# Two fused layers in fp32 split products: last down products bank by bank, first projection row tile by row tile

## The diff under test

In MLP 0 the down products of the last block's last three chunks are issued in another order: row tiles 0 and 1 first, each over its three chunks, then 2, then 3. Each bank has a semaphore of its own, on which VectorE waits to take it. The norm of the next stage's first batch is interleaved on VectorE with taking banks 0 and 1, and on GpSimd with their gamma and residual. The residual rows of tiles 2 and 3 of that block are loaded into act32, as soon as all of ul is written. The loads of the last block are all issued ahead of its stores. In attention 1 the first batch projects both column parts of row tile 0, then both of row tile 1; ScalarE takes them in that order. VectorE makes the low part of the out weights one iteration later. In MLP 1 the last two chunks of down products of the last block run bank by bank, and VectorE takes each bank as it is done.

```diff
--- before.py
+++ after.py
@@ -1484,7 +1484,8 @@
         y_bias, y_gamma, y_ready = sem("y_bias"), sem("y_gamma"), sem("y_ready")
 
 
-        last_gamma, last_ready = sem("last_gamma"), sem("last_ready")
+        last_loaded = [sem(f"last_loaded{i}") for i in range(TB)]
+        last_down, last_gamma, last_ready = [sem(f"last_down{t}") for t in range(TT)], sem("last_gamma"), sem("last_ready")
         TAKEN = 4
         NEXT_AT = {6: 0, 7: 1, 8: 2, 9: 3}
         EARLY = 3
@@ -1511,6 +1512,11 @@
                         for i in range(2):
                             sp.dma_start(gamma[:, i, :], scratch["gamma"][bass.ds(b.value() * 2 + i, 1), GAMMA2 * C:(GAMMA2 + 1) * C]
                                          .partition_broadcast(P).rearrange("p a c -> p (a c)")).then_inc(gamma_loaded, 16)
+                    if b.value() == NB - 1 and t >= TB:
+                        sp.wait_ge(ul_ready, NB * NJ)
+                        sp.dma_start(act32[:, t - TB, :], scratch["x1"][bass.ds((b.value() * TT + t) * P, P), :])\
+                          .then_inc(last_loaded[t - TB], 16)
+                        return
                     wait(sp, y_ready, b.count(TT, t - 1))
                     sp.dma_start(xres[:, t % 2, :], scratch["x1"][bass.ds((b.value() * TT + t) * P, P), :])\
                       .then_inc(res_loaded[t % 2], 16)
@@ -1545,12 +1551,16 @@
                 def body(b):
                     if b.value() == NB:
                         load_next_input()
-                    for t in range(TT):
-                        if (b - 1).live(NB):
+                    if b.value() == NB:
+                        for t in range(TT):
+                            back(b - 1, t)
+                        for t in range(TT):
+                            store(b - 1, t)
+                    elif (b - 1).live(NB):
+                        for t in range(TT):
                             back(b - 1, t)
                             if t > 0:
                                 store(b - 1, t - 1)
-                    if (b - 1).live(NB):
                         store(b - 1, TT - 1)
                     for t in range(TT):
                         if (b + 1).live(NB):
@@ -1568,9 +1578,15 @@
                     dense.roots(pool, b)
 
                 def residual(b, t):
+                    scale(b, t)
+                    add(b, t)
+
+                def scale(b, t):
                     pool.wait_ge(gamma_loaded, b.count(32, 32))
                     pool.wait_ge(y_bias, b.count(TT, t + 1))
                     pool.tensor_tensor(y[:, t, :], y[:, t, :], gamma[:, t // TB, :], ALU.mult).then_inc(y_gamma, 1)
+
+                def add(b, t):
                     pool.wait_ge(res_loaded[t % 2], b.count(32, 16 * (t // 2 + 1)))
                     pool.wait_ge(y_gamma, b.count(TT, t + 1))
                     pool.tensor_tensor(y[:, t, :], y[:, t, :], xres[:, t % 2, :], ALU.add).then_inc(y_ready, 1)
@@ -1580,10 +1596,14 @@
 
                 def body(b):
                     for s in range(NJ):
-                        if b.value() == NB and s < TB:
-                            attend.root(pool, At(0, 0), s)
-                        if s == OUT_AT and (b - 1).live(NB):
-                            for t in range(TT if b.value() < NB else TB):
+                        if b.value() == NB and s == 0:
+                            attend.root(pool, At(0, 0), 0)
+                            scale(b - 1, 0)
+                            attend.root(pool, At(0, 0), 1)
+                            add(b - 1, 0)
+                            residual(b - 1, 1)
+                        if s == OUT_AT and (b - 1).live(NB) and b.value() < NB:
+                            for t in range(TT):
                                 residual(b - 1, t)
                         pieces(b + 1, s, roots, ROOT_AT)
 
@@ -1655,14 +1675,27 @@
                                               [w[:, j, :] for w in W2], j == 0, j == NJ - 1)
                     last.then_inc(down_ready, 1)
 
+                def last_downs():
+
+                    b = At(0, NB - 1)
+                    for t, steps in ((0, (NJ - 3, NJ - 2)), (1, (NJ - 3, NJ - 2)), (0, (NJ - 1,)), (1, (NJ - 1,)),
+                                     (2, (NJ - 3, NJ - 2, NJ - 1)), (3, (NJ - 3, NJ - 2, NJ - 1))):
+                        for j in steps:
+                            pe.wait_ge(ul_ready, b.count(NJ, j + 1))
+                            last = split_products(pe, psD[t][:, :], (uh[:, j % 4, t * P:(t + 1) * P], ul[:, j % 4, t * P:(t + 1) * P]),
+                                                  [w[:, j, :] for w in W2], j == 0, j == NJ - 1)
+                        if steps[-1] == NJ - 1:
+                            last.then_inc(last_down[t], 1)
+
                 def body(b):
                     for s in range(NJ):
                         if b.live(NB):
                             up(b, s)
                         bb, j = chunk(b, s, DOWN)
-                        if bb.live(NB):
+                        if bb.live(NB) and b.value() < NB:
                             down(bb, j)
-                        if b.value() == NB and s == OUT_AT - 1:
+                        if b.value() == NB and s == 0:
+                            last_downs()
                             pe.wait_ge(act_ready, NB * NJ)
                             for pair in range(2):
                                 attend.transposes(pe, psU[pair], ident, At(0, 0), pair)
@@ -1688,7 +1721,10 @@
 
                 def add_bias(b, t):
                     dve.wait_ge(consts_loaded, 32)
-                    dve.wait_ge(down_ready, b.count(NJ, NJ))
+                    if b.value() == NB - 1:
+                        dve.wait_ge(last_down[t], 1)
+                    else:
+                        dve.wait_ge(down_ready, b.count(NJ, NJ))
                     wait(dve, stored[t], b.count(16, 0))
                     dve.tensor_tensor(y[:, t, :], psD[t][:, :], b2[:, :], ALU.add).then_inc(y_bias, 1)
 
@@ -1698,21 +1734,16 @@
                     dve.wait_ge(gamma_loaded, 32 * NB)
                     dve.wait_ge(y_bias, done)
                     dve.tensor_tensor(y[:, t, :], y[:, t, :], gamma[:, t // TB, :], ALU.mult).then_inc(last_gamma, 1)
-                    dve.wait_ge(res_loaded[t % 2], 32 * (NB - 1) + 16 * (t // 2 + 1))
+                    dve.wait_ge(last_loaded[t - TB], 16)
                     dve.wait_ge(last_gamma, t - TB + 1)
-                    dve.tensor_tensor(y[:, t, :], y[:, t, :], xres[:, t % 2, :], ALU.add).then_inc(last_ready, 1)
+                    dve.tensor_tensor(y[:, t, :], y[:, t, :], act32[:, t - TB, :], ALU.add).then_inc(last_ready, 1)
 
 
                 def body(b):
                     for s in range(NJ):
-                        if s == OUT_AT and (b - 1).live(NB):
+                        if s == OUT_AT and (b - 1).live(NB) and b.value() < NB:
                             for t in range(TT):
                                 add_bias(b - 1, t)
-                        if b.value() == NB and s == OUT_AT:
-                            for pair in range(2):
-                                attend.low(dve, At(0, 0), pair)
-                            for t in range(TB, TT):
-                                last_residual(t)
                         bb, j = chunk(b, s, ACT_LAG)
                         if bb.live(NB):
                             low_u(bb, j)
@@ -1722,10 +1753,18 @@
                         if b.value() == NB - 1 and s in NEXT_AT:
                             attend.weights.rest(dve, NEXT_AT[s])
                         if b.value() == NB and s == 0:
-                            for t in range(TB):
-                                attend.root_mean_square(dve, At(0, 0), t)
+                            add_bias(b - 1, 0)
+                            attend.root_mean_square(dve, At(0, 0), 0)
+                            add_bias(b - 1, 1)
+                            attend.root_mean_square(dve, At(0, 0), 1)
                             for t in range(TB):
                                 attend.normalise(dve, At(0, 0), t)
+                            add_bias(b - 1, 2)
+                            last_residual(2)
+                            add_bias(b - 1, 3)
+                            attend.low(dve, At(0, 0), 0)
+                            last_residual(3)
+                            attend.low(dve, At(0, 0), 1)
                         pieces(b + 1, s, statistics, STATS_AT)
                         pieces(b + 1, s, normalise, NORM_AT)
                         if s == NJ - 1 and (b + 1).live(NB):
@@ -1974,12 +2013,14 @@
                         take_qa(b + 1, 0)
                     if back:
                         take_probs(b - 1, 7)
+                    if (b + 1).first():
+                        take_qb(b + 1, 0)
                     if front:
                         take_qa(b + 1, 1)
                     if now:
                         softmax(b, 2)
```

(27 more changed lines are left out.)

## The computation

```python
def _L0_cond_ref(...):
    ...                                             # attention of layer 0, into x
    h = _gelu_tanh((_ln(x) * (scale2 + 1.0) + shift2) @ Wfc1.T + bfc1)
    x = x + (h @ Wfc2.T + bfc2) * gamma2
    return x

def _L1_cond_ref(...):
    res = x
    h = ada_rms(x, time_emb, ln1_w, ln1_tw)
    q = (h @ Wq.T)...; k = (h @ Wk.T)...; v = (h @ Wv.T)...
    q = apply_rope(q, pos_ids)
    k = apply_rope(k, pos_ids)
    ...                                             # softmax(q k / 8) v
    x = res + ctx @ Wo.T
    res = x
    h = ada_rms(x, time_emb, ln2_w, ln2_tw)
    mlp = jax.nn.silu(h @ Wg.T) * (h @ Wu.T) @ Wd.T
    return res + mlp
```

## Where the time went without the edit

| what | before |
|---|---|
| time, median of 3 runs | 3074.51 us (3072.7 to 3081.01) |
| time of the profiled execution | 3077.81 us |
| its span | 3075.6 us |
| TensorE matmul busy | 2948.8 us (96%) |
| VectorE busy | 1355.8 us (44%) |
| ScalarE busy | 1311.0 us (43%) |
| GpSimd busy | 883.0 us (29%) |
| busy tenths of TensorE, 40 slices of 77 us | 6899999997999999999699999699999999999999 |

### Its profile

How to read it: one execution, slowest core, us unless ns; L and a number is a source line. 1 busy time by engine, 2 the same in 40 slices (tenths; PEclk the granted TensorE clock), 3 DMA queues, 4 the chain that set the end, 5 groups by cost and what they waited for, 6 DMA issues and landing times. The chain is left out here.

```text
span 3075.6 us, 45430 instructions
## 1 busy us (share of the span) xinstructions
PE 2948.8 (96%) x16020; PEld 2347.9 (76%) x16020; DVE 1355.8 (44%) x3638; ACT 1311.0 (43%) x3273; POOL 883.0 (29%) x740
## 2 busy tenths in 40 slices
PE   6899999997999999999699999699999999999999
PEld 4677777775888888888577777588878888888887
DVE  5777777774322222222566666442333332222222
ACT  4777778775423333322466666322222231111111
POOL 2788888883011111011455555100000000000000
PEclk9999999998999999999899999899999999999999
DMA  3011111115111110111211111411111231111111
GB/s 141 25 49 49 49 49 49 49 39 187 58 48 48 48 49 17 31 48 38 87 47 62 65 65 50 145 55 55 55 55 55 90 123 61 56 41 42 42 41 41
DMA packets 90848, 185.39 MB, mean 60 GB/s; under 512 B 10305, under 2 KB 12993, under 8 KB 88193
## 3 DMA queue, kind: packets, MB, share of 16 engines
q1 hardware_dynamic: 83712, 169.91, 16.1%
q10 hardware_dynamic: 6912, 12.59, 1.2%
HBM read 131.01 MB, written 51.45 MB: 59 GB/s over the span
## 5 line engine op out<-in xcount | busy, mean ns | idle before, releaser
L97 PE MATMUL m_psU<-m_hh,m_up_high 128*128 128x512 f32 x1024 | 407.2, 398 | 13.3 <-PEq L54 6.8
L99 PE MATMUL m_psU<-m_hh,m_up_low 128*128 128x512 f32 x1024 | 402.9, 393 | 0.0
L98 PE MATMUL m_psU<-m_hl,m_up_high 128*128 128x512 f32 x1024 | 402.8, 393 | 0.0
L99 PE MATMUL m_psD<-m_down_high,m_ul 128*128 128x512 f32 x1024 | 402.0, 393 | 0.0
L97 PE MATMUL m_psD<-m_down_high,m_uh 128*128 128x512 f32 x1024 | 402.0, 393 | 0.0
L98 PE MATMUL m_psD<-m_down_low,m_uh 128*128 128x512 f32 x1024 | 401.7, 392 | 0.0
L2602 DVE TENSOR_TENSOR m_u<-m_psU,m_gate 128x512 f32<-128x512 f32 x128 | 88.8, 694 | 632.9 <-PE m_psU L99 632.8
L1599 ACT ACTIVATE m_act<-m_psU,m_b 128x512 f32<-128x512 f32 x128 | 88.1, 688 | 447.5 <-PE m_psU L99 447.4
L721 ACT ACTIVATE a_prob<-a_prob,a_nmax 128x256 f32<-128x256 f32 x512 | 253.3, 498 | 26.8 <-DVE a_nmax L1224 26.8
L97 PE MATMUL a_psF<-a_qkv_high,a_hh 128*128 128x512 f32 (+1 forms) x640 | 244.4, 382 | 20.7 <-PEq L54 13.5
L616 POOL TENSOR_TENSOR a_prob<-a_prob,a_rd 128x512 f32<-128x512 f32 x208 | 232.6, 1136 | 109.8 <-DVE a_rd L1234 108.8
(11 more groups left out here) (199 smaller groups left out, 5849.7 us busy)
## 6 DMA issues: line engine op xcount, KB each, us to landing
a_xin<-x SPq DMA_DIRECT2D x32, 512.0 KB, 4.8
a_xres<-x SPq DMA_DIRECT2D x64, 256.0 KB, 4.3
x<-a_y SPq DMA_DIRECT2D x64, 256.0 KB, 2.0
m_xin<-x SPq DMA_DIRECT2D x64, 256.0 KB, 5.1
m_xres<-x SPq DMA_DIRECT2D x64, 256.0 KB, 5.3
x<-m_y SPq DMA_DIRECT2D x64, 256.0 KB, 2.0
hidden<-m_h SPq DMA_DIRECT2D x8, 1024.0 KB, 5.0
x3h<-m_y SPq DMA_DIRECT2D x32, 256.0 KB, 2.2
```

The lines of the kernel that those rows point to most:

```text
L97: eng.matmul(out, stat[0], mov[0], start=first, stop=False)
L98: eng.matmul(out, stat[0], mov[1], start=False, stop=False)
L99: return eng.matmul(out, stat[1], mov[0], start=False, stop=last)
```

## Forecast, written ahead of the run

With TensorE busy nearly throughout and the same matmuls, only gaps at the MLP 0 handover and the end could win: 1.9 + 4 + 1.5 = 7.4 us off 3074.51 us, so 3067 us, range 3062.5 to 3071.5 us.

## Timing with the edit

About level: a run takes 0.18% less time than it did.

The kernel after takes 3071.22 us (median of 19 runs, 3063.53 to 3076.34). In the same comparison the kernel before takes 3076.95 us (median of 19 runs, 3069.23 to 3081.99). The ratio is 0.9982, with a 95% interval of 0.9975 to 0.9988, so the change makes the kernel 5.5 us faster, with an interval of 3.7 to 7.7 us (0.0018, 0.0012 and 0.0025 of 3076.95).

A forecast was written before the change was run, and what follows sets the result against it.

The forecast's parts named there:

- Forecast for the end: End of the program: three of four banks are taken while TensorE still works, only the last follows, worth 1.9 us.
- Forecast for the handover: MLP 0 to attention 1: early residual load and banks 0 and 1 taken early bring the barrier 4 us earlier.
- the later transposes: Handover from MLP 0: the second root waits behind a product of GpSimd, so the transposes start some 0.9 us later.
- Forecast for attention 1: First batch of attention 1: 3.5 us less wait for the second rotation, about 2 us lost later, net 1.5 us.
- the order of the row tiles: First batch of attention 1: row tile 0 is whole 12 products sooner, about 2 us.
- The loss by the low part: First full iteration of attention 1: 3 us of VectorE for the out weights' low part land there, costing about 2 us.
- moving the low part alone: Attention 1, out weights' low part made later: 1.5 us less wait against 2 us lost, about 0.5 us lost.

## Review

### Why the prediction was right in its direction and too large in its sum

The main cause of the measured gain of 5.5 us (ratio 0.9982, 0.9975 to 0.9988) is the shorter handover from MLP 0 to attention 1, with 3.1 us, and next the shorter end of the program, with 2.05 us. From the last down product of MLP 0 to the first product of attention 1 the trace shows 14.80 us before and 11.73 us after; from the last product of the program to the end of the span 6.70 and 4.65 us. With the edits of MLP 0 alone the handover was 11.75 us and the kernel took 3071.81 us against 3076.32 us (ratio 0.9986, 0.9976 to 0.9996); with the edits of MLP 1 alone the end was 4.64 us. The edits of attention 1 show no gain: with them alone the ratio was 0.9998 (0.9989 to 1.0008). 3.1 + 2.05 - 0.2 (lost in attention 1) = 4.9 us, well inside the interval.

The sum of the forecast was 7.4 us. Its time, 3067 us, was taken from 3074.51 us, a median of three runs of the kernel before, which took 3076.95 us beside the kernel after. The measured 3071.22 us lie inside the stated range of 3062.5 to 3071.5 us, but only 0.28 us from its end: the gain was over-estimated, and the time of before under-estimated.

Point by point:

- Forecast for the end: three of four bank sums move under the products, 1.9 us. Measured 2.05 us, of which 1.8 us are the sums (from the start of the last product to the end of the last sum 2.9 us before and 1.1 us after). Right.
- Forecast for the handover: the first product of attention 1 comes 4 us earlier, with the transposes 0.9 us later, as the second root waits behind a product of GpSimd. Measured 3.07 us, with the transposes 2.1 us later. Right was that the last residual sum decides, and that it no longer waits for its load. The reason given for the later transposes was wrong: the second root waits 0.35 us for VectorE's variance and not for GpSimd. The norm starts only when VectorE has taken the first bank, and VectorE then works through banks, norm and residual sums, from 1471.96 to 1484.35 with no idle time over 0.45 us. Three of its operations there are slower beside GpSimd: scaling the second row tile of the norm took 1.48 us (0.49 us before, without GpSimd), the product of a bank's rows with gamma 0.97 us (0.68 us without), and a residual sum 1.57 us (0.69 us without). These 2.2 us lie on the chain that decides, and are more than the 0.9 us by which the forecast missed. The Trainium skill, "GPSIMD Engine Reference", "Key points", says that GpSimd shares its SBUF interfaces with VectorE and contends with VectorE instructions of two SBUF inputs or in a two-port mode. The trace agrees: a sum of a PSUM bank kept its 0.68 us beside GpSimd at 1478.32.
- Forecast for attention 1: 3.5 us less waiting for the rotation, of which about 2 us by the order of the row tiles, and 2 us lost to the out weights' low part, net 1.5 us. This is the step that failed; the trace shows 62.33 us before and 62.54 us after, from the first product of the stage to the first residual sum, 0.2 us worse. The wait for the rotation fell from 6.39 to 3.38 us (3.0 us), with another 0.6 us of waiting for ScalarE at the second row tile's first projection product. That this is near 3.5 us is luck, for its parts were wrong. With the new order and the low part left in its old place the wait was 6.17 us, and the first scores came only 0.3 us earlier than without the new order (19.15 against 19.45 us), not 2 us: TensorE waits for both row tiles, and the second is projected last in either order. Moving the low part on top of that gave 2.6 us at the first scores; what it gives without the new order wasn't tried. The loss by the low part was about right: in its new place it brought waits of 1.21 and 0.34 us, and from the fourth head's transposes to the last transposes of the rotated rows it took 7.32 us (1522.67 to 1529.99) instead of 5.74 us (1527.72 to 1533.46), 1.6 us lost.
- What the sum left out is TensorE's clock. It falls to half (from 2.4 to 1.2 GHz) at the wait for the rotation in both kernels: in before within the wait, 2.8 us ahead of its end, and in after about 0.9 us behind its end. So the shorter wait moved the low stretch from waiting onto work: the gap between the first and the second scores grew from 5.75 to 7.54 us, 1.8 us lost. When that wait was filled with 21 products that nobody reads, the clock stayed at 1.0 and the gap was 4.77 us (the kernel took 3069.19 us against 3075.61 us). The fill shows that the clock was the cause. The loss doesn't come each time: with the edits of attention 1 alone the wait was the same 3.38 us, but the low stretch behind it was half as long, and the gap was 5.84 us.
- For moving the low part alone, the forecast's terms come to about 0.5 us lost (1.5 us of wait less 2 us). With it back in its old place, and all else of the change kept, the kernel took 3068.98 us against 3076.32 us, the ratio was the same 0.9982 (0.9971 to 0.9994), and the first residual sum came 0.56 us earlier. So the move doesn't pay. Its three terms were 2.6 us gained at the first scores, 1.6 us lost to the clock between the scores (5.95 against 7.54 us) and 1.6 us lost at its new place. With the attention 1 edits alone a second fall of the clock came, behind the waits at the new place, and the first residual sum came 1.0 us later than before.

Why one profile of each kernel misleads here: the spans of the two profiled executions differ by 1.7 us only (3075.6 and 3073.9 us). By the starts of the same sums the kernel after was 3.47 us ahead at the first residual sum of attention 1 and 0.21 us behind at the last: from the first to the last residual sum of attention 1 it took 400.82 us against 397.14 us, with the same work in both. But with the edits of MLP 1 alone, whose attention 1 is that of before, that stretch took 400.61 us. So such a difference comes without the change too, and one trace of each kernel can't lay it on the change. The traces show stops of TensorE there that nothing in the profile releases, of 0.2 to 2.7 us, and behind some of the long ones the clock falls as well (after 2.04 us and 2.22 us in the kernel after; in before, with stops up to 1.58 us, it doesn't fall there). The runs of one kernel spread over 13 us (3063.53 to 3076.34 us for after), which is more than the effect, and only the medians of many runs, and positions within the traces, carry it.

### What to carry to other kernels

Where the last matmuls of a stage collect into several banks, finishing bank by bank lets all but one bank's follow-up run beside TensorE, at no cost in matmuls. At the program's end it was worth the length of the sums that it moved (1.8 us for three). At a barrier look first whether the engine that takes the banks has idle time under the products: here VectorE's own chain set the new handover. A wait of TensorE that becomes shorter need not bring its length: look at the granted clock behind it, for if the clock falls either way, the low stretch moves from idle time onto products. A tile that is made ready sooner gains nothing where the wait is for the last tile. And an operation moved out from beside GpSimd's work has to go where GpSimd is idle, or the same contention is paid at the new place (1.71 and 1.23 us for GpSimd's sums beside the low part at either place, 0.79 and 0.25 us without it).

### What the runs showed of the hardware

The clock's fall isn't the same in every execution. The waits of 1.21, 0.34 and 1.3 us at the moved low part brought no fall in the trace of the whole change, and brought one in both other kernels that have it there (half clock from 1530 to 1536 with the attention 1 part alone, and from 1527 to 1530 with the filled wait). The Trainium skill, "TensorE: Matmul & The Clock Gate", Part 1, names these two states of the clock, 1.2 and 2.4 GHz, and says that where it changes varies from run to run. In the windows of these traces the granted clock is 0.50 or 1.00, and between them only where it changes. That it varies between runs of one kernel isn't shown here, as each kernel has one trace.

Stops of TensorE that nothing in the profile releases come in attention 1 in all seven traces, and differ in length. At three places all seven have one: 131 to 138, 268 to 275 and 323 to 331 us behind the first product of the stage. Some of them, in us from there (length in brackets), before: 133.2 (0.24), 188.3 (0.73), 326.9 (1.58); after: 134.2 (2.04), 190.6 (0.63), 330.1 (2.22); with the edits of MLP 1 alone: 137.2 (1.67), 329.7 (0.61). The stop at 134.2 us in the timeline of TensorE after:

```profile
1622.21 1.08 PE L2121 MATMUL a_psF<-a_pT,a_raw 128*64 128x256 f32 x8 [2.04 <-issue]
...
1624.46 0.47 PE L98 MATMUL a_psF<-a_qkv_low,a_hh 128*128 128x320 f32 x1
```

The same place in the timeline of before:

```profile
1624.81 1.08 PE L2080 MATMUL a_psF<-a_pT,a_raw 128*64 128x256 f32 x8 [0.24 <-issue]
```

And the windows of after behind it, in stretches of 2 us (busy time and count of TensorE, weight loads, VectorE, ScalarE and GpSimd, then the granted clock, the DMA share and GB/s):

```profile
1622.00:1624.00 2.00, 1.79 (x11) 1.35 (x12) 1.89 (x8) 0.00 (x0) 1.41 (x2) 0.80 0.00 0
1624.00:1626.00 2.00, 2.00 (x9) 2.00 (x8) 1.82 (x5) 1.02 (x4) 1.14 (x2) 0.50 0.00 0
1626.00:1628.00 2.00, 2.00 (x15) 1.96 (x15) 0.00 (x0) 0.97 (x4) 1.45 (x2) 0.84 0.00 0
```

After the 2.04 us stop the granted clock is 0.50, and the products are 0.47 us long instead of 0.31 us; after the 0.24 us stop of before nothing of the kind follows. At 62 us into the stage the kernel after was 3.47 us ahead by the span's start (1550.50 against 1553.97 for the first residual sum); behind this stop it was 1.08 us ahead (1635.53 against 1636.61). What makes TensorE stop wasn't tried. The Trainium skill, "Runtime: NRT & Kernel Launch", "Instruction fetch mechanics", says that each engine's instructions are streamed from memory in blocks of 16 KiB over a DMA queue of their own, mostly hidden. The page of after has 130 packets and 2.13 MB in such a queue, 16.4 KB each, which agrees with the block. The trace of after doesn't bear out the plain guess that a late block stops TensorE: the last packet of that queue ahead of the 2.04 us stop starts at 1616.9 and takes 1.2 us, so it has landed some 2 us before the stop begins at 1620.2, and the next one comes 11 us behind it. Yet each of the two stops of over 2 us ends some 5 us behind the start of such a packet (5.3 and 5.1 us). The cause stays open.
